# Two channel tiles interleaved on VectorE, with their operands in the free halves of PSUM banks, and VectorE taking one residual and one norm tile of the first half pair

## The chip, the cores and the metric

The kernel runs on one core of a Trainium2 chip. The metric is the device time of one execution in microseconds (us), the median over runs. A profile of one execution gives the start and the length of every instruction on each engine: TensorE (PE; PEld is its weight load), VectorE (DVE), ScalarE (ACT), GpSimd (POOL) and SyncE (SP), whose queue issues nearly all transfers.

## The reference, cut to what matters

Sixteen sequences of 256 tokens and 512 channels go through one attention-like recurrence (WKV) along the tokens and one feed-forward block with 4-bit weights and a low-rank addition, each behind a layer norm and added back to the input.

```python
x = x + wkv(time_decay, time_first, layernorm(x), ctx)
x = x + ffn(layernorm(x), ...)
# wkv, without its running maximum: w = -exp(time_decay), u = time_first
#   y_t = (aa + e^(u+k_t) v_t) / (bb + e^(u+k_t));  aa, bb = e^w aa + e^(k_t) v_t, e^w bb + e^(k_t)
w_up = ((w_up_q - 7.5) * scale).T        # scale repeated over blocks of 64
y1 = x1 @ w_up + b_up + x1 @ lora_a @ lora_b
y2 = relu(y1) @ w_down + b_down + relu(y1) @ lora_a2 @ lora_b2
```

## The kernel before, in words

The tokens are worked off in eight pairs of sequences (512 tokens each), and the feed-forward block of a pair is 16 hidden tiles (`HT`), each an `up` of 12 matmuls and a `down` of 12 (three products of high and low halves for each of four tiles of 128). The first pair is split in two half pairs, `FIRST` (columns 0 to 255) and `SECOND` (256 to 511). While the first half pair's 16 hidden tiles run, all weights are unpacked: ScalarE takes 7.5 off (`weight_centre`), GpSimd multiplies by the scale (`weight_scale`), TensorE turns it and adds the low-rank part into a PSUM bank (`weights(n)`), ScalarE and VectorE write the high and low halves (`weight_hi`, `weight_lo`). From the third unit on (the second half pair, then pairs 1 to 7) TensorE has only the matmuls. Each engine's order is written out by hand, and semaphores join them; SyncE's queue issues in order and waits in order.

Nothing of this starts before the first half pair's attention and second norm are done; that opening is what the change rewrites. Its layer norm row is formed by VectorE and GpSimd (`stats1`, `ln1`), ScalarE takes the exponential (`exp_k`), TensorE turns it into channel tiles (`turn_e`), four of them (`c` = 0 to 3, 128 channels each, 256 columns for a half pair). For a channel tile:

- ScalarE copies e scaled by alpha to `ea` (`exp_scaled`); VectorE forms the product `kv` with v (L1031), the running sum over `ea` (a scan and a one-column copy, L1018 and L1022) and the denominator `den` (L1040).
- ScalarE scales `kv` to `kva` (`kv_scaled`) and takes a first guess at minus the reciprocal of `den` (`seed`: a logarithm and an exponential, into `mix`); VectorE makes the sum over `kva`, then one refinement step in two instructions (L1061, L1063), then the numerator (L1075).
- GpSimd multiplies the two (`wkv`, L538) and takes the result off x (`residual`, L546); TensorE turns the sum back to token rows in `acc[0]` and `acc[1]` (`turn_x1_first`).

After the fourth tile VectorE takes the second norm's statistics (`norm_stats`), GpSimd forms its row (`ln2`), ScalarE applies it to both token tiles (`norm`, L742), TensorE turns the result (`turn_n`, L1402) and the first `up` starts. VectorE works the four tiles off one after another, and its loop is

```python
for c in range(KT):
    denominator(0, FIRST, c)
    finish(0, FIRST, c)          # sums, refine, numerator
```

PSUM has eight banks of 512 columns: `turn[0..1]`, `y1[0..1]`, `acc[0..3]`. In this stage only the columns 0 to 255 of the two `turn` banks are in use, and `acc[3]` is empty until `weights(3)`. `ea`, `kva`, `kv`, `past`, `den` and `mix` are in SBUF.

## Time and profile before

| what | value |
|---|---|
| median of 3 runs | 810.88 us (810.38 to 811.1) |
| the profiled execution | 811.27 us, its span 809.5 us, granted TensorE clock 1.0 |
| TensorE busy | 764.6 us, 94% of the span |
| VectorE, ScalarE, GpSimd busy | 546.9, 334.8 and 328.5 us |
| DMA | 54.68 MB, 68 GB/s over the span |
| work by the chain that ended last | PE 83%, DVE 7%, ACT 3%, POOL 3%, issue 3% |

The span counts from the first instruction; the 1.77 us between it and the time lie outside. A row of the timeline gives the start and the length of an instruction, then engine, line, operation, output<-inputs, and in brackets how long the engine had idled before it and what released it. Rows that merge several instructions carry xN.

### The profile page before, as it was taken

How to read it: one execution, taken by the hardware profiler on the slowest of the kernel's cores; microseconds unless marked ns; L12 is line 12 of the kernel's file. 1: busy time of each engine (PE TensorE's matmuls, PEld its weight loads, DVE VectorE, ACT ScalarE, POOL GpSimd, SP SyncE). 2: the span in 40 equal slices, each digit the busy share in tenths (PEclk: the TensorE clock that was granted, in tenths of full speed). 3: DMA queues.
4: the chain of work that ended last, by engine and by line, in shares of the span. 5: the costliest groups of instructions: out<-in, count | busy, mean ns of one | idle time of the engine just before them, and what ended most of it. 6: DMA issues, size and time to landing. Idle time of an engine off the chain costs nothing.

```text
span 809.5 us, 10866 instructions
## 1 busy us (share of the span) xinstructions
PE 764.6 (94%) x3708; PEld 634.3 (78%) x3708; DVE 546.9 (68%) x734; ACT 334.8 (41%) x588; POOL 328.5 (41%) x297
## 2 busy tenths in 40 slices
PE   1488889899999999999999999999999999999998
PEld 1487888898888888888888888888888888888886
DVE  6778589869974799459874798559965798530001
ACT  4577664544333442434333433443343433432121
POOL 4659644427332454217432453216422544211221
PEclk9999999999999999999999999999999999999999
DMA  7264432034100530042100430052101400010001
GB/s 227 80 201 141 121 87 71 27 97 139 53 0 6 177 104 0 0 146 87 52 0 25 156 104 0 0 174 74 37 0 45 150 13 0 0 53 0 1 2 52
DMA packets 34606, 54.68 MB, mean 68 GB/s; under 512 B 8112, under 2 KB 10160, under 8 KB 34576
## 3 DMA queue, kind: packets, MB, share of 16 engines
q1 hardware_dynamic: 34576, 54.32, 21.3%
q8 instruction: 14, 0.23, 0.1%
q14 instruction: 16, 0.13, 0.1%
HBM read 45.89 MB, written 8.42 MB: 67 GB/s over the span
## 4 chain that ended last, share of the span: by engine, by line
PE 83%; DVE 7%; ACT 3%; POOL 3%; issue 3%; DMA 0%; SPq 0%; DVEq 0%; POOLq 0%; ACTq 0%
PE y L1420 14%; PE y L1419 13%; PE acc L1437 13%; PE y L1417 13%; PE acc L1436 13%; PE acc L1435 13%; DVE past L1018 2%; POOL wq_dn L572 1%; PE acc L1359 1%; DVE den L1040 1%; DVE den L1063 1%; DMA x_odd<-in_lora_rows 0%; POOL x_even L546 0%; DVE den L1061 0%; DVE kv L1031 0%
## 5 line engine op out<-in xcount | busy, mean ns | idle before, releaser
L563 POOL TENSOR_TENSOR h_lo<-relu,h_hi 128x512 fp32r<-128x512 f32 (+1 forms) x137 | 177.9, 1299 | 368.5 <-ACT relu L790 350.1
L784 ACT ACTIVATE h_hi<-y,bias_up 128x512 fp32r<-128x512 f32 (+1 forms) x144 | 92.3, 641 | 321.1 <-PE y L1420 320.5
L1417 PE MATMUL y<-n_hi,up_hi 128*128 128x512 f32 (+1 forms) x576 | 213.2, 370 | 3.2 <-ACT relu L790 3.1
L1420 PE MATMUL y<-n_hi,up_lo 128*128 128x512 f32 (+1 forms) x576 | 215.1, 373 | 0.0
L1419 PE MATMUL y<-n_lo,up_hi 128*128 128x512 f32 (+1 forms) x576 | 213.4, 370 | 0.0
L1437 PE MATMUL acc<-h_lo,dn_hi 128*128 128x512 f32 (+1 forms) x576 | 213.2, 370 | 0.0
L1436 PE MATMUL acc<-h_hi,dn_lo 128*128 128x512 f32 (+1 forms) x576 | 212.7, 369 | 0.0
L1435 PE MATMUL acc<-h_hi,dn_hi 128*128 128x512 f32 (+1 forms) x576 | 212.1, 368 | 0.0
L1417 PEld LDWEIGHTS y<-n_hi,up_hi 128*128 128x128 f32 x576 | 108.8, 189 | 24.3 <-ACT relu L790 4.1
L1419 PEld LDWEIGHTS y<-n_lo,up_hi 128*128 128x128 f32 x576 | 108.8, 189 | 21.8
L1436 PEld LDWEIGHTS acc<-h_hi,dn_lo 128*128 128x128 f32 x576 | 108.3, 188 | 21.0
L1420 PEld LDWEIGHTS y<-n_hi,up_lo 128*128 128x128 f32 x576 | 108.8, 189 | 19.6
L1435 PEld LDWEIGHTS acc<-h_hi,dn_hi 128*128 128x128 f32 x576 | 108.3, 188 | 20.2
L1437 PEld LDWEIGHTS acc<-h_lo,dn_hi 128*128 128x128 f32 x576 | 108.3, 188 | 19.4
L790 ACT ACTIVATE relu<-y,bias_up 128x512 f32<-128x512 f32 (+1 forms) x144 | 91.5, 636 | 0.0
L1045 DVE RECIPROCAL den<-den 128x512 f32<-128x512 f32 x24 | 80.5, 3353 | 0.8
L1223 DVE SCALAR_TENSOR_TENSOR x_odd<-acc,bias_dn,x_odd 128x512 f32<-128x512 f32 x16 | 11.4, 751 | 86.1 <-PE acc L1437 86.1
L535 POOL TENSOR_TENSOR mix<-mix,den 128x512 f32<-128x512 f32 x28 | 44.4, 1584 | 57.9 <-DVE mix L1072 57.9
L1018 DVE TENSOR_TENSOR_SCAN past<-omega,ea 128x255 f32<-128x255 f32 x64 | 56.8, 923 | 0.0
L1018 DVE TENSOR_TENSOR_SCAN past<-omega,kva 128x255 f32<-128x255 f32 x64 | 48.4, 793 | 0.8
L722 ACT ACTIVATE kva<-kv,alpha 128x512 f32<-128x512 f32 (+1 forms) x36 | 24.3, 675 | 45.3 <-DVE kv L1031 45.1
L1156 DVE SCALAR_TENSOR_TENSOR past<-turn,past 128x512 f32<-128x512 f32 x7 | 4.8, 692 | 48.8 <-ACT past L770 48.8
(140 smaller groups left out, 733.3 us busy)
## 6 DMA issues: line engine op xcount, KB each, us to landing
vin<-in_ctx_t SPq DMA_DIRECT2D x28, 256.0 KB, 5.0
mix<-in_x_t SPq DMA_DIRECT2D x24, 256.0 KB, 3.2
wq_up<-in_q_up SPq DMA_DIRECT2D x16, 256.0 KB, 2.9
wq_dn<-in_q_dn SPq DMA_DIRECT2D x16, 256.0 KB, 3.2
x_odd<-in_x_t SPq DMA_DIRECT2D x16, 256.0 KB, 3.4
out<-x_even SPq DMA_DIRECT2D x16, 256.0 KB, 5.5
out<-x_odd SPq DMA_DIRECT2D x16, 256.0 KB, 5.5
bc<-scratch SPq DMA_DIRECT2D x6, 512.0 KB, 4.2
```

The source lines that it names most:

```text
L535: nc.gpsimd.tensor_tensor(mix[:, c, :], mix[:, c, :], den[:], ALU.mult).then_inc(wkv_done, 1)
L563: nc.gpsimd.tensor_tensor(h_lo[s][:, part], relu[:, relu_columns(js, i)], h_hi[s][:, part].bitcast(F32), ALU.subtract).then_inc(hlo_done, 1)
L784: nc.scalar.activation(h_hi[s][:, part], y1[i % 2][:, cols], ACT.Relu, bias=bias_up[:, i:i + 1]).then_inc(hhi_done, 1)
L790: nc.scalar.activation(relu[:, rpart], y1[i % 2][:, cols], ACT.Relu, bias=bias_up[:, i:i + 1]).then_inc(relu_done, 1)
L1018: nc.vector.tensor_tensor_scan(state[:, a + 1:a + SEQ], omega[:, c:c + 1].broadcast_to([P, SEQ - 1]), step[:, a:a + SEQ - 1], 0.0, ALU.mul ...
L1045: nc.vector.reciprocal(den[:], den[:]).then_inc(rec_done, 1)
L1417: nc.tensor.matmul(y1[i % 2][:, cols], up_hi[:, k, cut], n_hi[:, k, cols], start=(k == 0), stop=False)
L1419: nc.tensor.matmul(y1[i % 2][:, cols], up_hi[:, k, cut], n_lo[:, k, cols], start=False, stop=False)
L1420: last = nc.tensor.matmul(y1[i % 2][:, cols], up_lo[:, k, cut], n_hi[:, k, cols], start=False, stop=(k == KT - 1))
L1435: nc.tensor.matmul(bank, dn_hi[:, i, cut], hi, start=begins, stop=False, skip_group_check=js != ALL)
L1436: nc.tensor.matmul(bank, dn_lo[:, i, cut], hi, start=False, stop=False, skip_group_check=js != ALL)
L1437: last = nc.tensor.matmul(bank, dn_hi[:, i, cut], lo, start=False, stop=(i == HT - 1), skip_group_check=js != ALL)
```

## The change

For the first half pair only:

- VectorE's four channel tiles are interleaved: the product of tile c, half of the refinement of tile c-1, the running sum over e of tile c, the other half of the refinement and the numerator of c-1, the denominator and the second sum of c.
- The operands of that work move. `ea` and the guess go to the columns of the `turn` bank that the half pair does not use (`ea_of`), `kva` to `acc[3]` (`kva_of`), `kv` and `past` get both halves of their tiles, so that two channel tiles live at once. For `SECOND`, `ea` and the guess go to the free half of the `turn` bank too.
- Since a bank now holds the guess, `turn_e` of tile c+2 waits for the refinement of tile c (`ref_done`) instead of its denominator (`den_done`), `turn_e(SECOND, 3)` comes at hidden tile 3 instead of 2, and `weights(3)`, whose bank is `acc[3]`, comes behind `turn_x1_first(3)` and `turn_e(SECOND, 0)` and `(SECOND, 1)`.
- The last tile's multiplication and residual go from GpSimd to VectorE (`last_residual`), and the second of the two norm tiles goes from ScalarE to VectorE.
- The first weight tile's unpacking goes from VectorE (`dequantise`, one instruction) to ScalarE and GpSimd like the others; the first low-rank column part's low half goes from VectorE to GpSimd (`cols_low_first`).
- alpha and beta are made by ScalarE from one transfer that ScalarE's queue issues, instead of by GpSimd from two transfers of SyncE; omega stays on GpSimd.
- SyncE's issues are in another order: the low-rank rows, v and the second half pair's tokens ahead of the first weights.

```diff
+def other_half(js):
+    return columns(SECOND if js == FIRST else FIRST)
...
+def kv_columns(js, c):
+    return den_columns(js, c) if js == FIRST else columns(js)
...
+def past_columns(js, of_v):
+    return other_half(js) if js == FIRST and of_v else columns(js)
...
+        def ea_of(js, c):
+            return ea[:] if js == ALL else turn[c % 2][:, other_half(js)]
...
+        def kva_of(js, c):
+            return acc[3][:, den_columns(js, c)] if js == FIRST else kva[:, columns(js)]
...
             for j in FIRST:
                 load_mix(0, j)
-            sp.dma_start(par[:, 0, :], decay).then_inc(par_in, 16)
-            sp.dma_start(par[:, 1, :], first).then_inc(par_in, 16)
-            load_weights(0)
             sp.dma_start(rows_raw, lora_rows).then_inc(lora_in, 16)
             load_v(0, FIRST, 0)
-            load_cols(0)
             for j in SECOND:
                 load_mix(0, j)
+            load_cols(0)
+            load_weights(0)
+            load_v(0, FIRST, 1)
+            load_v(0, FIRST, 2)
             load_weights(1)
-            load_v(0, FIRST, 1)
+            load_v(0, FIRST, 3)
...
+            ln1(1, SECOND)
+            cols_low_first()
+            pool.wait_ge(cols_first, 1)
+            weight_scale(0)
             weight_scale(1)
             wkv(0, FIRST, 0)
+            residual(0, FIRST, 0)
             weight_scale(2)
-            residual(0, FIRST, 0)
             wkv(0, FIRST, 1)
-            ln1(1, SECOND)
-            weight_scale(3)
             residual(0, FIRST, 1)
             wkv(0, FIRST, 2)
             residual(0, FIRST, 2)
-            wkv(0, FIRST, 3)
-            residual(0, FIRST, 3)
+            weight_scale(3)
+            ln2(0, FIRST)
             weight_scale(4)
-            ln2(0, FIRST)
             weight_scale(5)
...
-            norm(0, FIRST, acc)
+            norm(0, FIRST, acc, FIRST[:1])
...
+            def last_residual(u, js, c):
+                dve.wait_ge(x_half[u], 16 * KT)
+                dve.wait_ge(num_done, KT * u + c + 1)
+                dve.wait_ge(ref_done, 2 * (KT * u + c) + 2)
+                dve.wait_ge(wkv_done, KT * u + c)
+                y = mix[:, js[0]:js[-1] + 1, c * P:(c + 1) * P]
+                nc.vector.tensor_tensor(y, y, den[:, den_columns(js, c)].rearrange("p (j t) -> p j t", t=P),
+                                        ALU.mult).then_inc(wkv_done, 1)
...
+            def norm(u, j, bank):
+                dve.wait_ge(ln2_done, u + 1)
+                nc.vector.tensor_scalar(xin[:, j, :], bank[j % 2][:], rstd2[:, j:j + 1], shift2[:, j:j + 1], ALU.mult,
+                                        ALU.add).then_inc(n_done, 1)
...
-            dequantise(0)
             split_rows()
             stats1(1, SECOND, [mix[:, j, :] for j in SECOND], SECOND)
-            dve.wait_ge(par_done, 2)
-            for c in range(KT):
-                denominator(0, FIRST, c)
-                finish(0, FIRST, c)
-                if c == 0:
-                    cols_lo(0)
+            product(0, FIRST, 0)
+            dve.wait_ge(omega_done, 1)
+            past_sums(0, FIRST, 0)
+            full_sums(0, FIRST, 0)
+            sums(0, FIRST, 0)
+            for c in range(1, KT):
+                product(0, FIRST, c)
+                refine_half(0, FIRST, c - 1)
+                past_sums(0, FIRST, c)
+                refine_rest(0, FIRST, c - 1)
+                numerator(0, FIRST, c - 1)
+                full_sums(0, FIRST, c)
+                sums(0, FIRST, c)
+            refine(0, FIRST, KT - 1)
+            numerator(0, FIRST, KT - 1)
+            last_residual(0, FIRST, KT - 1)
             weight_lo(0)
+            norm_stats(0, FIRST, acc)
             weight_lo(1)
-            norm_stats(0, FIRST, acc)
             denominator(1, SECOND, 0)
+            norm(0, 1, acc)
             cols_lo(1)
...
-            pe.wait_ge(den_done, 1)
+            pe.wait_ge(ref_done, 2)
             turn_e(FIRST, 2)
             pe.wait_ge(rows_done, 2)
             weights(0)
+            pe.wait_ge(ref_done, 4)
+            turn_e(FIRST, 3)
             turn_x1_first(0)
-            pe.wait_ge(den_done, 2)
-            turn_e(FIRST, 3)
             weights(1)
             turn_x1_first(1)
             weights(2)
             turn_x1_first(2)
-            weights(3)
             turn_x1_first(3)
             pe.wait_ge(e_done, JT)
-            pe.wait_ge(den_done, KT)
+            pe.wait_ge(ref_done, 2 * KT)
             turn_e(SECOND, 0)
             turn_e(SECOND, 1)
+            pe.wait_ge(pasta_done, 3 * KT)
+            weights(3)
```

VectorE's rows for the second channel tile (c = 1) of the first half pair, before; `den<-den,mix` are the two instructions of the refinement and `mix<-kv,beta,past` is the numerator:

```order
L1031 TENSOR_TENSOR kv<-turn,vin 128x256 [waits num_done,v_in1,ea_done]
L1018 SCALAR_TENSOR_TENSOR past<-omega,ea 128x255
L1022 COPY past<-ea 128x1
L1040 SCALAR_TENSOR_TENSOR den<-turn,beta,past 128x256 [waits pastb_done,par_done]
L1018 SCALAR_TENSOR_TENSOR past<-omega,kva 128x255 [waits den_done,kva_done]
L1022 COPY past<-kva 128x1
L1061 TENSOR_TENSOR den<-den,mix 128x256 [waits inv_done]
L1063 SCALAR_TENSOR_TENSOR den<-den,mix 128x256 [waits ref_done]
L1075 SCALAR_TENSOR_TENSOR mix<-kv,beta,past 128x2x128 [waits pasta_done,ref_done]
```

The same stretch on VectorE after the change, from the product of tile 1 to its second sum; `turn` as a scan's or a refinement's input is the free half of that bank, and `acc` is `kva`:

```order
L1066 TENSOR_TENSOR kv<-turn,vin 128x256 [waits v_first1,ea_done]
L1128 TENSOR_TENSOR den<-den,turn 128x256 [waits inv_done]
L1052 SCALAR_TENSOR_TENSOR past<-omega,turn 128x255 [waits den_done]
L1056 COPY past<-turn 128x1
L1135 SCALAR_TENSOR_TENSOR den<-den,turn 128x256 [waits ref_done]
L1151 SCALAR_TENSOR_TENSOR mix<-kv,beta,past 128x2x128 [waits pasta_done]
L1087 SCALAR_TENSOR_TENSOR den<-turn,beta,past 128x256 [waits pastb_done,beta_done]
L1052 SCALAR_TENSOR_TENSOR past<-omega,acc 128x255 [waits num_done,kva_done]
L1056 COPY past<-acc 128x1
```

The two refinement instructions and the numerator in this piece belong to tile 0, and they now stand between instructions of tile 1 instead of behind their own tile's sums.

TensorE's rows from `turn_x1_first(2)` to the first turn of the normed tiles, before; `acc<-ident,x_even` are the turns of x, `turn<-ident,mix` is `turn_e(SECOND, ...)`, and `acc<-ident,wq_dn` with the row behind it is `weights(3)`:

```order
L1394 MATMUL acc<-ident,x_even 128x128 [waits res_done]
L1394 MATMUL acc<-ident,x_even 128x128
L1359 MATMUL acc<-ident,wq_dn 128x128 [waits scaled]
L1359 MATMUL acc<-ident,wq_dn 128x128 x3
L1372 MATMUL acc<-rows,dn_lo 128x512 [waits cols_done]
L1394 MATMUL acc<-ident,x_even 128x128 [waits res_done]
L1394 MATMUL acc<-ident,x_even 128x128
L1379 MATMUL turn<-ident,mix 128x128 [waits den_done,e_done]
L1379 MATMUL turn<-ident,mix 128x128 x3
L1402 MATMUL y_0<-ident,x_odd 128x128 [waits n_done,wlo_done]
```

And the same stretch of TensorE after the change:

```order
L1483 MATMUL acc<-ident,x_even 128x128 [waits res_done]
L1483 MATMUL acc<-ident,x_even 128x128
L1483 MATMUL acc<-ident,x_even 128x128 [waits res_done]
L1483 MATMUL acc<-ident,x_even 128x128
L1468 MATMUL turn<-ident,mix 128x128 [waits ref_done,e_done]
L1468 MATMUL turn<-ident,mix 128x128 x3
L1448 MATMUL acc<-ident,wq_dn 128x128 [waits scaled,pasta_done]
L1448 MATMUL acc<-ident,wq_dn 128x128 x3
L1461 MATMUL acc<-rows,dn_lo 128x512 [waits cols_first]
L1491 MATMUL y_0<-ident,x_odd 128x128 [waits n_done,wlo_done]
```

`weights(3)` has moved from ahead of the last turn of x to behind the first two turns of the second half pair, next to the turn of the normed tiles.

## Rows read from the trace of the kernel before

**Rows 1.** Busy time by stretch; TensorE, its weight load, VectorE, ScalarE, GpSimd, clock, DMA.
```profile
0.00:32.76 32.76, 9.75 (x36) 7.39 (x36) 24.19 (x52) 16.47 (x32) 19.93 (x37) 1.00 0.53 171
40.04:105.00 64.96, 55.94 (x435) 52.91 (x434) 46.08 (x82) 44.97 (x97) 45.58 (x51) 1.00 0.53 156
200.00:809.50 609.50, 606.13 (x2603) 488.27 (x2601) 390.58 (x468) 220.81 (x357) 214.25 (x162) 1.00 0.16 51
```
**Rows 2.** The chain that ended last, 0 to 40 us: start, length, what.
```profile
1.65 0.42 SPq L384
...
3.54 3.95 DMA x_odd<-in_lora_rows
...
9.61 1.30 DVE st L1004 x2
...
32.77 0.49 PE acc L1394
...
38.36 0.66 PE y L1402 x2
```
**Rows 3.** The timeline of 4.9 to 10 us: first statistics, norm row, first scaled copy.
```profile
4.90 0.25 DVE L1010 BATCH_NORM_AGGREGATE mv<-st 128x2 f32<-128x6 f32 x2
...
5.71 0.20 POOL L513 TENSOR_TENSOR var<-mv,eps 128x2 f32<-128x2 f32 x1
...
9.65 0.47 ACT L715 ACTIVATE ea<-turn,alpha 128x256 f32<-128x256 f32 x1 [0.39 <-PE turn L1379]
```
**Rows 4.** The timeline of the first channel tile, VectorE and ScalarE.
```profile
11.21 0.42 DVE L1031 TENSOR_TENSOR kv<-turn,vin 128x256 f32<-128x256 f32 x1
11.55 0.68 DVE L1018 TENSOR_TENSOR_SCAN past<-omega,ea 128x255 f32<-128x255 f32 x1
...
12.39 0.48 DVE L1040 SCALAR_TENSOR_TENSOR den<-turn,beta,past 128x256 f32<-128x256 f32 x1
...
13.01 0.69 DVE L1018 TENSOR_TENSOR_SCAN past<-omega,kva 128x255 f32<-128x255 f32 x1
...
13.36 0.42 ACT L737 ACTIVATE mix<-mix 128x256 f32<-128x256 f32 x1
...
13.81 0.43 DVE L1061 TENSOR_TENSOR den<-den,mix 128x256 f32<-128x256 f32 x1
...
14.73 1.15 DVE L1075 SCALAR_TENSOR_TENSOR mix<-kv,beta,past 128x256 f32<-128x256 f32 x1
```
**Rows 5.** The timeline: GpSimd's scaling beside that numerator, and the last numerator and residual.
```profile
14.44 1.16 POOL L572 TENSOR_TENSOR wq_up<-wq_up,scales 128x512 f32<-128x512 f32 x1 [3.02 <-ACT wq_up L661]
...
30.55 0.48 DVE L1075 SCALAR_TENSOR_TENSOR mix<-kv,beta,past 128x256 f32<-128x256 f32 x1
...
31.98 0.73 POOL L546 TENSOR_TENSOR x_even<-x_even,mix 128x256 f32<-128x256 f32 x1
```
**Rows 6.** The timeline in the weight stage: GpSimd beside VectorE, and a wait of TensorE.
```profile
45.24 1.47 POOL L572 TENSOR_TENSOR wq_dn<-wq_dn,scales 128x512 f32<-128x512 f32 x1 [7.05 <-ACT wq_dn L661]
...
45.83 0.68 DVE L981 TENSOR_TENSOR up_lo<-acc,up_hi 128x512 fp32r<-128x512 f32 x1
...
57.24 1.29 DVE L1018 TENSOR_TENSOR_SCAN past<-omega,ea 128x255 f32<-128x255 f32 x1
...
62.30 0.66 PE L1359 MATMUL acc<-ident,wq_up 128*128 128x128 f32 x4 [1.72 <-POOL wq_up L572]
```
**Rows 7.** The timeline: a turn of one channel tile on TensorE.
```profile
22.47 0.64 PE L1379 MATMUL turn<-ident,mix 128*128 128x128 f32 x2
```
**Rows 8.** The timeline: weights(3) and its kind on TensorE and ScalarE.
```profile
29.50 0.58 ACT L677 ACTIVATE dn_hi<-acc 128x512 fp32r<-128x512 f32 x1
...
29.55 1.06 PE L1359 MATMUL acc<-ident,wq_dn 128*128 128x128 f32 x4
...
29.98 0.62 ACT L661 ACTIVATE wq_up<-wq_up 128x512 f32<-128x512 int32 x1
...
30.27 0.78 PE L1372 MATMUL acc<-rows,dn_lo 96*128 96x512 f32 x1
```

More of the change, by code:

```diff
@@ L33 @@
 CUT = HID // CUTS
-BY_DVE = 1
 EARLY = 4
@@ L246, in build @@
         bc_in = sem("bc_in")
+        v_first = [sem(f"v_first{c}") for c in range(KT)]
         v_in = [sem(f"v_in{s}") for s in range(2)]
@@ L737, in seed, with norm @@
                 nc.scalar.activation(place, place, ACT.Exp, scale=-1.0).then_inc(inv_done, 1)
-            def norm(u, js, bank):
+            def norm(u, js, bank, of):
                 act.wait_ge(ln2_done, u + 1)
-                for j in js:
+                for j in of:
                     nc.scalar.activation(xin[:, j, :], bank[j % 2][:], ACT.Identity, bias=shift2[:, j:j + 1],
@@ L864, in _ @@
                 if i == 8:
-                    norm(1, SECOND, turn)
+                    norm(1, SECOND, turn, SECOND)
                 if i in (9, 10):
@@ L1012, in scan @@
             def scan(state, step, js, c, done):
-                cols = columns(js)
-                for a in range(cols.start, cols.stop, SEQ):
+                for a in range(0, len(js) * P, SEQ):
                     nc.vector.tensor_tensor_scan(state[:, a + 1:a + SEQ],
@@ L1037, in denominator @@
                 else:
-                    dve.wait_ge(par_done, 3)
+                    dve.wait_ge(beta_done, 1)
                 dve.wait_ge(pastb_done, 3 * done + 3)
-                nc.vector.scalar_tensor_tensor(out=den[:, den_columns(js, c)], in0=turn[c % 2][:, cols], scalar=beta[:, c:c + 1],
-                                               in1=past[:, cols], op0=ALU.mult, op1=ALU.add).then_inc(den_done, 1)
+                nc.vector.scalar_tensor_tensor(out=den[:, den_columns(js, c)], in0=turn[c % 2][:, cols],
+                                               scalar=beta[:, c:c + 1], in1=past[:, past_columns(js, False)],
+                                               op0=ALU.mult, op1=ALU.add).then_inc(den_done, 1)
+            def denominator(u, js, c):
+                product(u, js, c)
+                past_sums(u, js, c)
+                full_sums(u, js, c)
             def invert(u, c):
```

162 lines of the change are left out of this document (95 added, 67 removed).

## The prediction

> **What bounds the kernel now.** I read the stretches first, then the chain of waits that ended last, then the timeline of the first 40 us. The stretches show three regimes [rows 1]. From 200 us on TensorE is busy 606.1 of 609.5 us, so that time saved before it is kept to the end, and nothing there is touched. In the weight stage (40 to 105 us) TensorE is busy 55.9 of 65 us. In the opening, up to 32.76 us, it is busy 9.75 us only, and VectorE 24.2: the opening is a latency chain, and VectorE is on it. The chain says where [rows 2]: a transfer of low-rank rows (3.54 plus 3.95), VectorE's statistics, VectorE's channel tiles with GpSimd between them, the last turn of x at 32.77, the first turn of the normed tiles at 38.36. What counts is when that last row starts. The weight stage is paced by its own steps (each load of a weight waits for the turn of an earlier one), so it should start earlier by as much.
>
> The profiled execution took 811.27 us, 0.39 over the median of 810.88; I sum against it and take 0.39 off at the end. What these three runs can tell from no change is about 0.2%, 1.6 us.
>
> **Start of the first channel tile.** Before, the product started at 11.21 [rows 4], behind VectorE's own work: the rows came at 3.54 + 3.95 = 7.49, their split took until 9.61 (2.12), the second half's statistics until 11.21 (1.60) [rows 2]. Now the rows are the third issue, at 1.65, where a small transfer stood. With the same 3.95 they land at 5.60, and VectorE is free at 5.60 + 2.12 + 1.60 = 9.32; the unpacking it loses lay in the wait for the rows and counts nothing. The product also needs ScalarE's scaled copy, which ended at 9.65 + 0.47 = 10.12. Its source, GpSimd's norm row, started at 5.71, although the statistics were done at 4.90 + 0.25 = 5.15 (the second of two lies in that row) [rows 3]: a power for the recurrence's constants was in front. With those constants loaded first by another queue the row can start near 5.25, and the copy ends near 9.65. So the product starts at 9.65, 1.56 earlier. Bounds: 10.12 if the norm row gains nothing (+0.47), 9.35 if all is early. alpha and beta are four tiny instructions on ScalarE; no row shows one, but even at the 0.47 of a 256-column copy each they end 1.9 us after the transfer, while ScalarE still waits for the norm row.
>
> **The four tiles.** The first tile stays serial: 11.21 to 13.81 is 2.60 [rows 4], so tile 1 starts at 12.25. A round of the new order, by starts: product 0.34 (11.21 to 11.55), half of the refinement 0.35 (0.43 less the 0.08 that neighbours overlap), scan with its copy 0.80 (13.01 to 13.81), rest of the refinement 0.46 (half of 13.81 to 14.73), numerator 0.48, denominator 0.40, second scan with copy 0.80: 3.63 us. Before, ScalarE's two-step guess stood in the open in each tile; now its 0.9 us (two instructions as the one at 13.36) lie beside VectorE's next sums and product.
>
> The numerator has two prices: 1.15 beside GpSimd's scaling and 0.48 alone [rows 4, 5]. The first ended at 15.88, 0.28 after GpSimd's 15.60: an instruction with all operands in SBUF seems to wait for GpSimd's. One with a PSUM operand does not: 0.68 in the middle of a scaling [rows 6]. So scans and refinements from a bank should keep their short times; the numerator, from SBUF, should not. Laying GpSimd's new order beside VectorE's, the numerators of tiles 0, 1 and 3 meet a `weight_scale` and that of tile 2 does not. Hence two rounds of 4.30 and one of 3.63: 12.25 + 12.23 = 24.48. Tile 3's denominator is done 0.80 before that, its guess 0.87 later, at 24.55; refinement 0.92, numerator 1.15, then the two instructions taken from GpSimd at 0.44 each: 27.50. TensorE's last turn of x then starts at 27.55, against 32.77: 5.22 earlier. Bounds: no numerator meets GpSimd, 2.0 better; the fourth too, 0.7 worse.
>
> No row has a scan or refinement from PSUM. The nearest speak for no or little extra: product with a PSUM input 0.42, refinement from SBUF 0.43; denominator with one 0.48, numerator without 0.48 [rows 4, 5]. The bounds are 0 and 0.06 each; over the 16 full-size ones on the path I take half, 0.5 us.
>
> The Trainium skill speaks against this placement ("VectorE: DVE Perf Modes", the section on the TRN2 errata): it gives VectorE a fixed 58 cycles per instruction from SBUF and 120 from PSUM, 62 cycles more, 0.065 us at the 0.96 GHz stated there. For 24 moved instructions (8 scans, 8 copies, 8 refinements) that makes an estimated 1.5 us, and the forecast would be 808.4 instead of 807.4. The rows of product and refinement above do not show it.
>
> **From the last turn of x to the normed tiles.** Before 32.77 to 38.36, 5.59 us, through statistics, GpSimd's row and ScalarE's two norm instructions [rows 2]. The change halves the last, but puts another chain beside it. `weights(3)` now stands on TensorE behind the last turn of x, and ScalarE's own order still has `weight_hi(3)` and a `weight_centre` ahead of the scaled copy that VectorE's `denominator(1, SECOND, 0)` needs, which stands ahead of VectorE's norm tile. So: 27.55 + 0.49 (turn of x) + 1.06 (four turns, as the four of 29.55) + 1.50 (`weights(3)`, 29.55 to 31.05) = 30.60; ScalarE 0.48 (29.50 to 29.98) and 0.62: 31.70 [rows 8]; copy 0.47 [rows 3]: 32.17; denominator 1.66 (11.21 to 12.87) [rows 4]: 33.83; norm tile 0.68, priced like 128x512 from PSUM [rows 6]: 34.51; with 0.14 to the turn: 34.65. The old path, one norm tile shorter, would end at 27.55 + 5.59 - 0.68 = 32.46 and no longer counts. This tail is 7.10 against 5.59: it gives 1.51 back. First turn: 34.65 against 38.36, 3.71 earlier. Bounds on the tail: 0.6 better if TensorE's turns overlap as closely as they issue, 0.7 worse if GpSimd's `weight_scale(3)` is late.
>
> **In the weight stage.** One scan over `ea` took 1.29 beside GpSimd [rows 6]; from a bank it should take 0.69. On the chain it stood ahead of ScalarE's guess, a weight step and TensorE's wait of 1.72 at 62.30. I credit 0.25, with bounds 0 and 0.6. The two turns of the second half pair that now wait for a refinement cost nothing as long as TensorE waits there for a weight anyway; uncovered, the first costs up to 0.6.
>
> **Sum.** 5.22 - 1.51 - 0.50 + 0.25 = 3.46 us earlier. 811.27 - 3.46 = 807.81, less 0.39: 807.4.
>
> **Rivals.**
> - *Part of the gain only* (0.3 to 2.2 us; about 809.6): all numerators meet GpSimd (0.7), the norm row starts as before (0.5), PSUM costs 0.06 (0.5) or more, and nothing in the weight stage. For it: each is in the bounds. Against: all must fall together.
> - *The weight stage absorbs it* (about 810.9, no change): an early start is met by weights that are not ready. For: `weights(3)` moves only about 0.5 us earlier in time, from 31.05 to 30.60. Against: the next weights need TensorE only behind the first `up`, and the loads are issued by turns that move too.
> - *Slower: the new ring is in the open* (about 813.5). The turn of tile c+1 may start only when tile c-1 is refined, not when its denominator is done. Then come TensorE's 0.64 [rows 7] and ScalarE's copy 0.47, with waits 1.2 us, ahead of the next product. VectorE covers this with numerator, denominator and sums (0.48 + 0.40 + 0.80 = 1.68). If TensorE is held in `weights(0)` by GpSimd's new first jobs, or ScalarE by a centring (0.62) and a `weight_hi` (0.58) ahead of the copy, cover is lost. To come out slower, each of three rounds must lose (3.46 + 1.6) / 3 = 1.7 us over what I sum; at 2.0 lost it is 813.5 by 6.0 - 3.46. For: both engines work in order. Against: by my times the copy of tile 2 is ready some 1 us before it is wanted.
> - *A larger gain* (about 805.3): no numerator meets GpSimd, and the tail's turns overlap.
>
> **How the numbers follow.** The forecast gets 0.60, its own range 806.0 to 808.9; the part gain 0.19, the absorbed one 0.07, slower 0.08, the larger gain 0.06. The range from 805.2 to 810.0 takes in the forecast, the larger gain's middle and most of the part gain. Faster by over 0.2% means below 809.26: 0.60 + 0.06 + 0.09 of the part gain, 0.75. The same: the other 0.10 of it and the 0.07, 0.17. Slower 0.08.
>
> **What would show it.** The first product should start near 9.65, and its row at tile 1 near 12.25. Numerators should show 1.15 beside a scaling and 0.48 without; scans from PSUM 0.68 to 0.74 even beside one. The last turn of x should start near 27.6 and the first normed turn near 34.7, behind VectorE's norm tile, with ScalarE waiting for `weights(3)`. The gap between the two traces should be the same at 45 and at 200 us. I am wrong if VectorE idles for the copy in tiles 2 and 3 (the ring), if the first normed turn is early but the turns at 100 us are not (absorbed), or if scans from a bank are long.

## The result and the profile after

The changed kernel took 804.06 us, the median of 4 runs (803.25 to 805.63), against 810.99 (810.38 to 812.14) for the kernel before on the same chip: a ratio of 0.9915 with a 95% interval of 0.9896 to 0.9934. It is faster by 6.9 us, where 3.5 were forecast; the time lies below the forecast's range. The profiled execution of after took 803.25 us (span 801.5), 8.02 less than that of before.

The first view is the stretches, with the columns of [rows 1]: the opening up to the first turn of the normed tiles, and the rest from 200 us.

```profile
0.00:32.75 32.75, 10.93 (x43) 8.52 (x43) 24.38 (x62) 18.96 (x40) 18.98 (x38) 1.00 0.63 189
200.00:801.50 601.50, 598.17 (x2568) 481.83 (x2567) 383.34 (x461) 217.35 (x351) 209.81 (x158) 1.00 0.15 49
```

The normed tiles' first turn now stands at 32.75, about where the last turn of x stood before (32.77). In that time VectorE works as much as in [rows 1], 24.38 us against 24.19, and more of what is needed is done: its instructions are shorter. From 200 us on TensorE is busy 598.17 of 601.5 us, as solidly as in [rows 1], so that all that was won lies in front.

The second view is the chain that ended last, start, length and what, in the first 35 us.

```profile
1.65 5.51 DMA x_odd<-in_lora_rows
...
14.83 0.70 PE turn L1468 x2
15.56 0.45 ACT turn L752
...
16.34 0.38 ACT turn L775
...
25.88 0.69 PE acc L1483 x2
26.57 0.85 PE turn L1468 x4
27.43 0.85 PE acc L1448 x4
...
28.75 0.60 ACT dn_hi L714
...
31.88 0.73 DVE x_odd L1171
32.75 0.66 PE y L1491 x2
```

It begins with the same low-rank rows as [rows 2], issued at 1.65 instead of 3.54, but they took 5.51 instead of 3.95. The ring of TensorE and ScalarE (14.83, 15.56, 16.34) is now on the chain between the tiles. Behind the last turn of x at 25.88 it goes the way that the prediction described: four turns of the second half pair, `weights(3)`, ScalarE, VectorE's denominator, VectorE's norm tile.

The third view is the timeline of VectorE and GpSimd in the channel tiles, and of TensorE, VectorE and ScalarE behind them, as in [rows 4, 5, 8]: start, length, engine, line, operation.

```profile
13.06 0.41 DVE L1066 TENSOR_TENSOR kv<-turn,vin 128x256 f32<-128x256 f32 x1
13.39 0.41 DVE L1128 TENSOR_TENSOR den<-den,turn 128x256 f32<-128x256 f32 x1
13.72 0.68 DVE L1052 TENSOR_TENSOR_SCAN past<-omega,turn 128x255 f32<-128x255 f32 x1
14.03 2.22 POOL L612 TENSOR_TENSOR wq_up<-wq_up,scales 128x512 f32<-128x512 f32 x2 [0.20 <-ACT wq_up L698]
14.37 0.41 DVE L1135 SCALAR_TENSOR_TENSOR den<-den,turn 128x256 f32<-128x256 f32 x1
14.70 0.65 DVE L1151 SCALAR_TENSOR_TENSOR mix<-kv,beta,past 128x256 f32<-128x256 f32 x1
...
18.05 0.48 DVE L1151 SCALAR_TENSOR_TENSOR mix<-kv,beta,past 128x256 f32<-128x256 f32 x1
18.49 1.04 POOL L612 TENSOR_TENSOR wq_dn<-wq_dn,scales 128x512 f32<-128x512 f32 x1 [0.69 <-ACT wq_dn L698]
...
18.85 0.67 DVE L1052 TENSOR_TENSOR_SCAN past<-omega,acc 128x255 f32<-128x255 f32 x1
...
19.49 0.42 DVE L1066 TENSOR_TENSOR kv<-turn,vin 128x256 f32<-128x256 f32 x1
20.10 0.42 DVE L1128 TENSOR_TENSOR den<-den,turn 128x256 f32<-128x256 f32 x1 [0.20 <-ACT turn L775]
...
22.47 0.69 DVE L1052 TENSOR_TENSOR_SCAN past<-omega,acc 128x255 f32<-128x255 f32 x1 [0.18 <-issue]
...
23.53 1.04 POOL L612 TENSOR_TENSOR wq_dn<-wq_dn,scales 128x512 f32<-128x512 f32 x1
23.93 0.92 DVE L1151 SCALAR_TENSOR_TENSOR mix<-kv,beta,past 128x256 f32<-128x256 f32 x1
...
35.00 0.41 PE L1509 MATMUL y<-n_hi,up_lo 128*128 128x256 f32 x1
35.21 0.41 PE L1506 MATMUL y<-n_hi,up_hi 128*128 128x256 f32 x1
...
64.89 0.68 DVE L1052 TENSOR_TENSOR_SCAN past<-omega,turn 128x255 f32<-128x255 f32 x1
...
66.24 0.39 ACT L773 ACTIVATE turn<-den 128x256 f32<-128x256 f32 x1 [0.25 <-DVE den L1087]
```

The products of tiles 1, 2 and 3 start at 13.06, 16.31 and 19.49. Scans and refinements from a bank take 0.67 to 0.69 and 0.41 to 0.42, inside GpSimd's scalings too (14.37, 18.85). The numerator, whose operands are all in SBUF, takes 0.65 or 0.92 where it runs into a scaling, and 0.48 where it starts 0.44 ahead of one (18.05). The matmuls of the first `up` start 0.21 us apart at 35.00 and 0.12 apart at 35.99.

Marks of the two executions (start in us; "predicted" from the prediction's own sums):

| mark | before | predicted | after |
|---|---|---|---|
| first product | 11.21 | 9.65 | 10.87 |
| product of tile 1 | 16.62 | 12.25 | 13.06 |
| last turn of x | 32.77 | 27.55 | 25.88 |
| first turn of the normed tiles | 38.36 | 34.65 | 32.75 |
| ScalarE's first hidden tile | 43.04 | | 36.73 |
| its eighth | 77.92 | | 69.94 |
| its 129th | 719.50 | | 711.54 |

The lead is 5.61 us at the normed tiles, 6.31 at the first hidden tile, 7.98 at the eighth, and 7.96 at the 129th. So the weight stage, for which 0.25 had been credited, gave 1.7 more, and nothing came or went behind it.

### The profile page after: what moved, and what is told of

It reads as the page before. It is cut to its first block, busy times and chain, and to the rows that moved or that the text cites. A ratio compares the mean times of both kernels' runs of the same rounds, so it can differ in the third digit from the quotient of the medians.

```text
span 801.5 us, 10866 instructions
## 1 busy us (share of the span) xinstructions
PE 763.3 (95%) x3708; PEld 633.3 (79%) x3708; DVE 541.0 (68%) x735; ACT 333.9 (42%) x592; POOL 320.7 (40%) x293
## 4 chain that ended last, share of the span: by engine, by line
PE 84%; DVE 7%; issue 3%; ACT 2%; DMA 2%; POOL 1%; SPq 1%; DVEq 0%; POOLq 0%; ACTq 0%
PE y L1509 14%; PE y L1508 14%; PE acc L1526 14%; PE acc L1525 14%; PE y L1506 13%; PE acc L1524 13%; DVE past L1052 2%; DMA wq_dn<-in_q_dn 1%; DMA x_odd<-in_lora_rows 1%; PE acc L1448 1%; ACT dn_hi L714 1%; DVE den L1135 0%; DVE den L1128 0%; DVE den L1087 0%; DVE kv L1066 0%
## 5 line engine op out<-in xcount | busy, mean ns | idle before, releaser
L1052 DVE TENSOR_TENSOR_SCAN past<-omega,ea 128x255 f32<-128x255 f32 x56 | 49.6, 925 | 0.0
L1052 DVE TENSOR_TENSOR_SCAN past<-omega,kva 128x255 f32<-128x255 f32 x60 | 46.2, 809 | 0.3
L761 ACT ACTIVATE kva<-kv,alpha 128x512 f32<-128x512 f32 (+1 forms) x32 | 22.3, 695 | 38.0 <-DVE kv L1066 37.8
```

What stands on the lines that cost most here:

```text
L1052: nc.vector.tensor_tensor_scan(state[:, a + 1:a + SEQ], omega[:, c:c + 1].broadcast_to([P, SEQ - 1]), step[:, a:a + SEQ - 1], 0.0, ALU.mul ...
```

## The experiments

Ratios are to the kernel before, run beside it on the same chip, with 95% intervals; e1 to e4, e5 to e8 and e9 to e12 were run together. Four spans of each trace are compared: the start of the first product; from it to the last turn of x ("tiles", 15.01 us in after); from there to the first turn of the normed tiles ("tail", 6.87); and the growth of the lead over before between the first and the eighth hidden tile ("stage", 1.67).

**e1, the changed kernel again.** No edit.

> The changed kernel once more, untouched, as the reference of this set. Ratio to the kernel before 0.991 to 0.992 (6.5 to 7.5 us faster). In its profile the last turn of x should start near 25.9 us, the first turn of the normed tiles near 32.75 us, and the shift against the kernel before should stop growing at the eighth hidden tile. One theory for part of the extra gain is TensorE's clock: if the first up changes from 0.21 us to 0.12 us between matmuls at another place than near 35.5 us, the time should move with it by some tenths of a us.

804.10 us (803.97 to 804.84), ratio 0.9911 (0.9895 to 0.9928). First product 10.34, tiles 15.01, tail 6.86, stage 1.97. Tiles and tail repeat to 0.01 us; what varies is the start (in all the runs but e8 the first product started between 9.96 and 11.81; see e8), and two effects of TensorE's pace. The stretches of e1 from 30 to 40 us and from 130 to 140 us, columns as in [rows 1], bear on them:

```profile
30.00:40.00 10.00, 7.49 (x44) 7.20 (x44) 7.28 (x16) 6.91 (x17) 2.16 (x3) 1.00 0.27 78
130.00:140.00 10.00, 8.19 (x56) 7.98 (x56) 9.72 (x13) 4.28 (x9) 6.29 (x6) 0.83 0.00 0
```

The first is the pace of the first `up`: in e1 its matmuls start 0.21 us apart from the second on, 34.25 to 36.39, and the next ones, from 38.11, 0.12 apart; in after the change comes half-way. The second is a dip: the granted clock is 0.83 from 130 to 140 us, that is, part of the stretch at the lower of the two levels (1.2 of 2.4 GHz), and 0.92 us of the lead are lost between the 16th and the 33rd hidden tile. TensorE was as busy in the same stretch of e7 (8.18 of 10 us) with a clock of 1.00. Such a dip of about the same size stands in the traces of e2 to e5 and e11 and not in the others, so it belongs to the execution.

**e2, order undone.** The four tiles serial again, the operands still in the banks.

```diff
             for c in range(1, KT):
+                refine(0, FIRST, c - 1)
+                numerator(0, FIRST, c - 1, True)
                 product(0, FIRST, c)
-                refine_half(0, FIRST, c - 1)
                 past_sums(0, FIRST, c)
-                refine_rest(0, FIRST, c - 1)
-                numerator(0, FIRST, c - 1)
                 full_sums(0, FIRST, c)
```

> The changed kernel with VectorE's four channel tiles of the first half pair one after another again, operands still in PSUM. Theory ORDER (the gain of the opening comes from hiding ScalarE's guess behind the next tile): a tile costs about 4.3 us instead of 3.2, the last turn of x starts 3 to 4 us later (near 29.5) and the time rises by about 3.5 us against the changed kernel. Theory PLACE (the gain comes from operands in PSUM that do not take turns with GpSimd): less than 1 us later, since only the guess of about 0.8 us less the sums that cover it comes into the open.

807.08 us (806.02 to 807.80), 0.9941 (0.9924 to 0.9957), 2.98 more than e1. Tiles 18.02 (3.01 longer), tail 6.86, stage 2.06. The timeline of the first tiles:

```profile
13.72 0.42 DVE L1128 TENSOR_TENSOR den<-den,turn 128x256 f32<-128x256 f32 x1 [0.21 <-ACT turn L775]
...
14.39 1.04 POOL L612 TENSOR_TENSOR wq_up<-wq_up,scales 128x512 f32<-128x512 f32 x1 [0.19 <-ACT wq_up L698]
14.63 1.08 DVE L1151 SCALAR_TENSOR_TENSOR mix<-kv,beta,past 128x256 f32<-128x256 f32 x1
...
19.09 1.03 DVE L1151 SCALAR_TENSOR_TENSOR mix<-kv,beta,past 128x256 f32<-128x256 f32 x1
19.11 0.72 POOL L578 TENSOR_TENSOR x_even<-x_even,mix 128x256 f32<-128x256 f32 x1
```

The refinement waits for ScalarE's guess in the open (0.21), and three of the four numerators are long. The first (1.08) runs into a scaling; the second and third (1.03 each) meet GpSimd's residual, which starts only 0.02 and 0.03 behind them. So the new order hides the guess and also shortens the numerators: the four take 3.62 us here and 2.53 in after, 1.09 of the 3.01.

**e3, place undone for the first half pair.** Interleaved as in after, `ea`, the guess and `kva` in SBUF.

```diff
         def ea_of(js, c):
+            if js == FIRST:
+                return ea[:, den_columns(js, c)]
             return ea[:] if js == ALL else turn[c % 2][:, other_half(js)]
...
-            return acc[3][:, den_columns(js, c)] if js == FIRST else kva[:, columns(js)]
+            return kva[:, den_columns(js, c)] if js == FIRST else kva[:, columns(js)]
```

> The changed kernel with the interleaved order kept, but the scaled copy, the guess and the scaled product of the first half pair in SBUF tiles. Theory PLACE: scans and refinements that run beside GpSimd grow from 0.68 and 0.42 us to 1.1 to 1.3 us; GpSimd is busy about 10 us of the 12.5 us from 12.5 us on, so the last turn of x starts 2 to 4 us later and the time rises by as much. Theory ORDER: durations stay as they are and the time stays within 0.7 us of the changed kernel.

807.68 us (805.53 to 810.34, 10 runs), 0.9945 (0.9932 to 0.9958). Tiles 19.24 (4.23 longer), tail 6.86, stage 1.85. Its timeline beside GpSimd:

```profile
14.11 1.26 POOL L605 TENSOR_TENSOR dn_lo<-up_lo_place,dn_lo 32x512 fp32r<-32x512 f32 x1
14.37 1.28 DVE L1130 TENSOR_TENSOR den<-den,ea 128x256 f32<-128x256 f32 x1
15.45 2.48 POOL L614 TENSOR_TENSOR wq_up<-wq_up,scales 128x512 f32<-128x512 f32 x2
15.57 1.52 DVE L1054 TENSOR_TENSOR_SCAN past<-omega,ea 128x255 f32<-128x255 f32 x1
...
17.06 1.15 DVE L1137 SCALAR_TENSOR_TENSOR den<-den,ea 128x256 f32<-128x256 f32 x1
```

The same three instructions took 0.41, 0.68 and 0.41 from a bank. Each ends behind GpSimd's: the refinement at 15.65, 0.28 after GpSimd's 15.37; the scan at 17.09, 0.54 after the first of the two scalings, which ended at 16.55; the rest of the refinement at 18.21, 0.28 after 17.93. So the banks keep VectorE out of GpSimd's way, and undoing this costs the tiles more than undoing the order (4.23 against 3.01). The Trainium skill ("SBUF — State Buffer", the section on the two separate sides) says that a VectorE operation with two SBUF inputs and a GpSimd operation that reads SBUF share a port pair as a lock, the later one waiting for the whole of the other; these rows agree with it, and those of after (14.37, 18.85) show that one input from PSUM is enough to stay out.

**e4, place undone for the second half pair.** `ea` back to SBUF for `SECOND`, the guess back to `mix`.

```diff
         def ea_of(js, c):
+            if js == SECOND:
+                return ea[:, columns(js)]
             return ea[:] if js == ALL else turn[c % 2][:, other_half(js)]
...
-                if js == ALL:
+                if js != FIRST:
                     act.wait_ge(pastb_done, 3 * (KT * u + c))
```

As there is one `ea` again, its copy also waits again for the sums of the tile before (the last two changed lines), as in before.

> The changed kernel with the second half pair's scaled copy and guess back in SBUF; the first half pair untouched. This tells where the 1.7 us come from that the changed kernel gains between the first and the eighth hidden tile (shift 6.31 to 7.98 us), of which I had credited 0.25. Theory PLACE: the opening stays as it is (first turn of the normed tiles near 32.75 us), the scan of the third channel tile and the refinements show 1.15 to 1.3 us again, and the shift at the eighth hidden tile falls back by 1.0 to 1.7 us. Rival (the stage gains because loads and weights stand otherwise to each other after an earlier start): the shift still grows to about 8 us and the time stays within 0.4 us.

806.45 us (805.99 to 806.83), 0.9937 (0.9921 to 0.9954), 2.35 more than e1. Tiles 15.01, tail 7.77 (0.91 longer), stage −0.08. Its timeline, in the tail and in the weight stage:

```profile
29.89 1.56 DVE L1063 TENSOR_TENSOR_SCAN past<-omega,ea 128x255 f32<-128x255 f32 x1
...
66.07 1.19 DVE L1063 TENSOR_TENSOR_SCAN past<-omega,ea 128x255 f32<-128x255 f32 x1
...
67.93 0.42 ACT L784 ACTIVATE mix<-den 128x256 f32<-128x256 f32 x1 [0.75 <-DVE den L1098]
```

The scan in the tail takes 1.56 instead of 0.68, which is the 0.9; and the lead no longer grows in the weight stage, where in e1, e2 and e3 it grows by 1.97, 2.06 and 1.85. This one edit turns the growth off, so the free half of the bank for `SECOND` is its cause. One part of it can be followed. In after the lead grows by 0.78 from the seventh to the eighth hidden tile, in e4 by nothing. Ahead of that step stands the scan of the fourth channel tile of `SECOND`: 1.19 here (66.07), as in before, and 0.68 in after (64.89). ScalarE's guess waits for the denominator behind that scan 0.75 here and in before, and 0.25 in after (66.24). The lines of before:

```profile
72.09 1.19 DVE L1018 TENSOR_TENSOR_SCAN past<-omega,ea 128x255 f32<-128x255 f32 x1
...
73.95 0.42 ACT L735 ACTIVATE mix<-den 128x256 f32<-128x256 f32 x1 [0.75 <-DVE den L1040]
```

**e5, `weights(3)` ahead of the last turn of x.** Its bank, `acc[3]`, is free once the last sum over `kva` is done.

```diff
+            pe.wait_ge(pasta_done, 3 * KT)
+            weights(3)
             turn_x1_first(3)
             pe.wait_ge(e_done, JT)
             pe.wait_ge(ref_done, 2 * KT)
             turn_e(SECOND, 0)
             turn_e(SECOND, 1)
-            pe.wait_ge(pasta_done, 3 * KT)
-            weights(3)
```

> The changed kernel with weights(3) put ahead of the last turn of x, as soon as the second sum of tile 3 has read its bank. Theory TAIL (the stretch from the last turn of x to the normed tiles is set by weights(3), ScalarE's half of it and the denominator ahead of VectorE's norm tile): the scaled copy of the second half pair moves some 2.4 us up, the norm tile starts about 1.5 us earlier, and the stretch shrinks from 6.87 to about 5.3 us. Rival: the norm row sets it (statistics, GpSimd), then nothing moves by more than 0.3 us.

801.91 us (801.12 to 802.35), 0.9890 (0.9873 to 0.9906). Tiles 15.18, tail 5.14 (1.73 shorter), stage 2.50. The timeline of e5 around `weights(3)`:

```profile
25.59 0.60 ACT L714 ACTIVATE dn_hi<-acc 128x512 fp32r<-128x512 f32 x1 [0.60 <-PE acc L1461]
...
30.49 0.66 PE L1491 MATMUL y<-ident,x_odd 128*128 128x128 f32 x2 [3.65 <-DVE x_odd L1171]
```

`weights(3)` ends ahead of the last turn of x, and `dn_hi`, at 28.75 in after, starts at 25.59. The tail of 7.1 was in the prediction, and its cause is the one that stands there: the place of `weights(3)`. The intervals of e5 and e1, which ran beside different runs of before, still lie over each other, so the gain is shown by the tail and not yet by the ratio.

**e6, e5 and the norm tile ahead of the denominator of the second half pair** (`cols_lo(1)` behind the low halves).

```diff
-            denominator(1, SECOND, 0)
             norm(0, 1, acc)
-            cols_lo(1)
+            denominator(1, SECOND, 0)
```

> As the run before, and VectorE's norm tile ahead of the second half pair's first denominator, with the low half of a low-rank column part behind the normed tiles. Theory TAIL: norm tile at the norm row, stretch about 4.7 us instead of 6.87, but the low halves of the normed tiles wait up to 0.5 us behind the denominator: 1.6 to 2.0 us faster than the changed kernel. Rival: the denominator, now later, delays the second half pair's chain and the weight stage gives it back.

801.93 us (800.90 to 802.42), 0.9893 (0.9876 to 0.9909). Tail 4.66, 0.48 shorter again, first hidden tile 0.88 earlier than in e5; but the stage gave 1.56, not 2.50, and the lead at the eighth hidden tile is 10.32 against 10.38. What is won on this path, the weight stage takes back, and the traces show where: up to the third hidden tile e6 leads e5 by 0.76, at the fourth by nothing (8.04 against 8.10). In between ScalarE waits for a weight's transfer:

```profile
48.06 0.63 ACT L698 ACTIVATE wq_dn<-wq_dn 128x512 f32<-128x512 int32 x1 [1.35 <-DMA wq_dn<-in_q_dn]
```

In e5 the same instruction starts at 47.99, behind a wait of 0.88. The weight comes no earlier for the earlier start.

**e7, TensorE kept busy.** Sixteen more turns behind `weights(3)`, which repeat those of `turn_e(SECOND, 1)`.

```diff
             weights(3)
+            for _ in range(8):
+                for j in SECOND:
+                    nc.tensor.transpose(turn[1][:, j * P:(j + 1) * P], mix[:, j, P:2 * P], ident[:])
```

> The changed kernel with TensorE turning the same second-half tile eight more times (16 matmuls of 128 columns, results the same) in its idle stretch ahead of the normed tiles. Theory CLOCK: the up starts with 0.12 us between matmuls instead of 0.21, the first hidden tile comes 0.5 to 1.0 us earlier after the first turn (4.0 to 4.7 us now), and the time falls by 0.4 to 1.0 us. Rival: what is gained there is lost later (the shift at the eighth hidden tile is the same), since GpSimd and ScalarE set the pace of the first hidden tiles.

802.83 us (801.79 to 804.45), 0.9909 (0.9892 to 0.9925). Tail 6.86, stage 1.70. The timeline of TensorE:

```profile
27.84 3.20 PE L1567 MATMUL turn<-ident,mix 128*128 128x128 f32 x16
32.08 0.41 PE L1491 MATMUL y<-ident,x_odd 128*128 128x128 f32 x2 [1.05 <-DVE x_odd L1171]
...
33.71 0.28 PE L1508 MATMUL y<-n_lo,up_hi 128*128 128x256 f32 x1
33.83 0.28 PE L1509 MATMUL y<-n_hi,up_lo 128*128 128x256 f32 x1
```

The turns of the normed tiles take 0.41 instead of 0.66, the first `up` runs at 0.12 us a matmul from its second on, and the first hidden tile follows the normed turn by 3.20 us, against 4.68 before, 4.69 in e1 and 3.98 in after. That is the price of the slow turns and the slow first `up`: 1.5 us. The whole is not shown to be faster than e1 by its ratio, since the intervals lie over each other.

**e8, the rows later.** The second half pair's tokens and v ahead of the low-rank rows, its statistics ahead of the split.

```diff
-            sp.dma_start(rows_raw, lora_rows).then_inc(lora_in, 16)
-            load_v(0, FIRST, 0)
             for j in SECOND:
                 load_mix(0, j)
+            load_v(0, FIRST, 0)
+            sp.dma_start(rows_raw, lora_rows).then_inc(lora_in, 16)
             load_cols(0)
...
-            split_rows()
             stats1(1, SECOND, [mix[:, j, :] for j in SECOND], SECOND)
+            split_rows()
```

> The changed kernel with the second half pair's tokens loaded ahead of the low-rank rows, and VectorE's statistics of them ahead of the split of the rows. This is for the step on the start: the first product came at 10.2 to 10.9 us in the changed kernel where I summed 9.65, because the rows took 5.5 us to land and not 3.95. Theory LANDING: VectorE idles less ahead of the rows and the first product starts 0.5 to 1.2 us earlier, with the time falling by as much. Rival: the transfers share the engines, so the sum of the landings is what counts, and the product stays within 0.3 us.

804.87 us (804.46 to 805.17), 0.9925 (0.9909 to 0.9942). First product 11.63, tiles 15.04, tail 6.86, stage 1.23. The timeline of VectorE:

```profile
9.53 0.76 DVE L997 CAST rows<-x_odd 96x512 fp32r<-96x512 f32 x2 [1.16 <-DMA x_odd<-in_lora_rows]
```

The statistics end at 8.38 and VectorE still waits 1.16 for the rows. The start did not move forward: issued 1.41 us later (3.06), the rows took 6.45 us to land (9.51), and the first product came 0.8 us behind that of after, which lies inside the spread of the other runs. The statistics in front with the rows still issued at 1.65 was not run.

The rows do not always set the start. Issued at 1.65 in all the other runs of this opening, they landed between 5.62 (e6) and 8.10 (e3). Where they landed at 6.19 or later, the product followed by 3.7 to 3.8 us. In e5, e6, e7 and e9 they landed by 5.81, near the 5.60 of the prediction, and VectorE then waited 0.54 for ScalarE's scaled copy, so that the product started at 9.99 to 10.18. The line of e5:

```profile
10.17 0.43 DVE L1066 TENSOR_TENSOR kv<-turn,vin 128x256 f32<-128x256 f32 x1 [0.54 <-ACT turn L752]
```

**e9, the last residual on GpSimd again.**

```diff
-            numerator(0, FIRST, KT - 1)
-            last_residual(0, FIRST, KT - 1)
+            numerator(0, FIRST, KT - 1, True)
...
             weight_scale(3)
+            wkv(0, FIRST, 3)
+            residual(0, FIRST, 3)
```

> The changed kernel with the last tile's multiplication and residual back on GpSimd, behind its scaling for weights(3). On VectorE the two take 0.42 and 0.43 us by the profile of the changed kernel, on GpSimd 0.73 each with a hop: if that stands in the open (theory OWN STEP) the last turn of x starts 0.5 to 0.9 us later and the time rises by that. Rival: GpSimd's residual runs beside VectorE's weight_lo, and the tail waits for ScalarE anyway, so nothing beyond 0.3 us shows at the first turn of the normed tiles.

804.24 us (803.83 to 805.85), 0.9925 (0.9908 to 0.9941). Tiles 15.74 (0.73 longer), tail 6.86. VectorE's two instructions (0.42 and 0.43) in place of GpSimd's two of 0.73 (24.27 and 25.14 in e9, behind a wait of 0.36) are worth 0.7.

**e10, both norm tiles on ScalarE again.**

```diff
-            norm(0, FIRST, acc, FIRST[:1])
+            norm(0, FIRST, acc, FIRST)
...
-            norm(0, 1, acc)
             cols_lo(1)
```

> The changed kernel with both norm tiles on ScalarE again. In the changed kernel ScalarE's norm tile starts at 30.63 us and takes 0.77, VectorE's runs from 31.80 to 32.60 behind a denominator; with both on ScalarE they would end near 32.1. Theory TAIL: the move to VectorE buys nothing in the changed order, the first turn of the normed tiles comes 0.3 to 0.5 us earlier with it undone. Rival (my sum): VectorE's tile saves about a norm instruction, so undoing costs 0.3 to 0.7 us.

803.46 us (802.54 to 803.93), 0.9911 (0.9894 to 0.9927). Tiles 15.01, tail 6.33, 0.54 shorter. ScalarE's pair in its timeline:

```profile
30.07 1.43 ACT L780 ACTIVATE x_odd<-acc,shift,rstd 128x512 f32<-128x512 f32 x2
```

In this order the norm tile on VectorE does not halve anything: it stands behind the denominator, and ScalarE has done both by 31.50, when in after VectorE's only starts at 31.80. The ratio is e1's, so only the tail is shown.

**e11, e5 and twelve of e7's turns** (`range(6)` behind the turns of the second half pair).

> weights(3) early (2.2 us below the changed kernel by its own) together with twelve more turns of a second-half tile in TensorE's idle stretch ahead of the normed tiles. If the two gains add (the clock high from the first up on), 3.0 to 3.6 us below the changed kernel, some 10.0 to 10.5 us below the kernel before; if the shorter idle stretch already serves the clock, no more than 2.5 us below the changed kernel.

802.27 us (800.44 to 803.60), 0.9886 (0.9870 to 0.9903). Tail 5.14. The timeline of TensorE:

```profile
31.75 0.41 PE L1491 MATMUL y<-ident,x_odd 128*128 128x128 f32 x2 [1.43 <-DVE x_odd L1171]
...
33.43 0.55 PE L1506 MATMUL y<-n_hi,up_hi 128*128 128x256 f32 x1 [0.61 <-DVE n_lo L1177]
```

The two gains did not add. The normed turns ran fast, but behind waits of 1.43 and 0.61 us the first `up` ran slow again, at 0.21 us a matmul from 33.78 to 36.13, and the first hidden tile followed the normed turn by 4.68 us, as without the turns.

**e12, e6 and ten such turns** (`range(5)`).

> As the run before, with VectorE's norm tile ahead of the denominator and ten more turns. By the two runs on weights(3) and the norm tile the weight stage took back what the norm tile gave, so 0 to 0.4 us against the run before; if the clock was what hid the gain there, up to 0.7 us faster.

801.21 us (800.56 to 801.60), 0.9879 (0.9862 to 0.9895): the lowest ratio of all, 0.0032 under e1's, some 2.6 us; the two intervals touch at 0.9895. First hidden tile 8.82 us ahead of before, the eighth 9.74. Its interval lies over those of e5, e6 and e11, so the added turns are not shown to bring anything beyond `weights(3)`.

## Why the prediction was right in direction and wrong in size

The mechanism that was forecast is at work, and the time moved the way that was forecast. Two steps failed by their size, both by too little gain: the price of a round of the four tiles, and the credit for the weight stage. The start failed the other way by 1.22, which hid part of the miss. The profiled gain is 8.02; the sum was 3.46. The terms, as predicted and as read from after (+ is later):

| step of the prediction | predicted | measured | difference |
|---|---|---|---|
| start of the first tile | 9.65 | 10.87 | +1.22 |
| the four tiles, first product to last turn of x | 17.90 | 15.01 | −2.89 |
| surcharge of PSUM operands | +0.50 | 0 | −0.50 |
| last turn of x to normed turn | 7.10 | 6.87 | −0.23 |
| normed turn to first hidden tile (before: 4.68) | no change | 3.98 | −0.70 |
| in the weight stage | −0.25 | −1.67 | −1.42 |

The differences come to −4.52, and 3.46 + 4.52 = 7.98, the lead at the eighth hidden tile.

- **Start.** The order of events was right (rows, split, second statistics, product); the duration of the transfer was not. The prediction took 3.95 us from one row; it took 5.51 here, and 3.97 to 6.45 in the other runs that issue it at 1.65. The second bound, ScalarE's copy, was priced a little short as well: it was to end near 9.65, ended at 9.77 in after and at 9.96 to 10.15 in the four runs where it set the start. Why the transfer took longer stays open. The DMA engines were busy 0.93 of its time in after and 0.79 in before, but 0.94 in e7, where it took 4.16.
- **The four tiles.** This step failed by its size, the largest of all, and by more than its bound (2.0 better): the serial first tile took 2.19 for 2.60, the three rounds 10.08 for 12.23, the end behind them 2.74 for 3.07. Its mechanism holds: the numerator pays beside GpSimd (0.65, 0.92, and three of four in e2), and operations from a bank do not. Two prices of the rounds were wrong. First, the clean round: 3.63 was summed from [rows 4], with 0.80 for a scan and its copy, which there contains the wait for ScalarE's guess (13.01 to 13.81), 0.46 for half a refinement, and 0.48 for a numerator, its length and not its advance. In after the scan and its copy advance VectorE by 0.65 (13.72 to 14.37) and half a refinement by 0.33 (13.39 to 13.72): product 0.33, refinement 0.66, two scans 1.30, numerator 0.40, denominator 0.40 make 3.09, 0.54 less per round. Second, which numerators meet a scaling: laid out by order, three; by time, the first started 0.67 us into the scaling and lost 0.17, the second started 0.44 ahead of one and lost nothing, the last lost 0.44. The third round lost 0.5 for ScalarE (waits of 0.20 at 20.10 and 0.18 at 22.47, with their gaps). The rival *A larger gain* (805.3, no numerator meets GpSimd), which had a chance of 0.06, comes nearest, but it is not what happened either: two numerators met GpSimd, and the shorter round and the weight stage were in no rival.
- **PSUM.** No surcharge is to be seen: scan 0.67 to 0.69 against 0.68 and 0.69 from SBUF, refinement 0.41 to 0.42 against 0.43. The half of the bound was too much. By the rule of the Trainium skill that was weighed ("VectorE: DVE Perf Modes", the section on the TRN2 errata), each moved instruction would by estimate be 0.065 us longer; the trace disagrees, and the measurement decides.
- **The tail** was right: 6.87 against 7.10, by the chain that the prediction gave. e5 shows that the place of `weights(3)` makes 1.73 of it, e10 that the norm tile moved to VectorE makes 0.54 of it.
- **TensorE's pace** was in no term. In before (40.39 to 42.52) and in e1 the first `up` runs at 0.21 us a matmul; in after it changes to 0.12 half-way, which brings the first hidden tile 0.70 forward. How much of that reaches the end is not shown: e1, without it but with its first product 0.53 earlier, leads by 8.11 at the eighth hidden tile, after by 7.98. That the two profiles differ by 8.0 and the medians by 6.9 has a plainer reason: the profiled execution of after lies 0.81 under its median, that of before 0.28 over its own.
- **In the weight stage.** This step failed too. 0.25 was credited with a bound of 0.6; 1.67 came, and 0.92 to 2.50 in the other runs with `SECOND` in the banks. The prediction priced one scan (1.29 to 0.69, [rows 6]) and credited 0.25 of its 0.6. But the second half pair has four tiles, and in more than one of them ScalarE's guess waits for VectorE's denominator, with ScalarE's next weight step queued behind it: before, it waited 1.33 at 59.19 and 0.75 at 73.95; after, 0.68 at 52.04 and 0.25 at 66.24. The second of these goes with 0.78 of the gain (e4). That such waits carry the rest was not shown; that the gain comes from the place of `SECOND`'s operands was, by e4.
- **Rivals.** *The new ring is in the open*: it is on the chain now, but costs VectorE only some 0.5 us in the third round, not the 1.7 per round that it needed. *The weight stage absorbs it*: the opposite came for this change; the absorption exists, though, and e6 shows it at work on a further 0.88: a weight's transfer that lands no earlier.

By part, from undoing one at a time: order 3.0 us, the first half pair's place 4.2 (both on the tiles), the second half pair's place 0.9 in the tail and 2.0 in the stage, the last residual 0.7; the norm tile −0.5. They overlap, because the order also moves numerators out of GpSimd's way; undoing order and place together was not run.

## What to carry to other kernels

A price taken from a row's start to the next row's start contains whatever the next one waited for; before such a price is multiplied by rounds, it should be checked against a place where the same two rows follow each other with no wait. Where VectorE and GpSimd work side by side, count for each VectorE operation whether all its inputs lie in SBUF, and lay the two engines' times, not their orders, beside each other. An operand move that is priced at one place can pay at its repetitions in the paced stage behind as well, so that stage needs its own sum. The length of one early transfer, read once, is one draw: the same one took 3.97 to 6.45 us in the runs of this opening.

## What was not expected of the hardware

- A refinement or numerator with both inputs in SBUF that runs into a GpSimd operation ends 0.28 us after it: numerator 15.88 behind 15.60 in [rows 4, 5], 24.85 behind 24.57 in after, 15.71 behind 15.43 in e2, refinement 15.65 behind 15.37 in e3. The longer scan (0.68 alone) ends 0.54 after it: 73.28 behind 72.74 in before, 67.26 behind 66.71 in e4. Starting 0.02 us ahead did not keep a numerator out (19.09 in e2), starting 0.44 ahead did (18.05 in after).
- One transfer, the low-rank rows, landed 3.95 us after its issue before, 5.51 in after, and 3.97 to 6.45 in the other runs that issue it at the same time; where it lands at 6.19 or later, the first product follows by some 3.7 us, and so does everything behind it.
- TensorE ran 256-column matmuls 0.21 us apart (1.2 columns per ns) for the whole first `up` of e1, where it had waited 4.04 us ahead of the normed turns, although the granted clock from 30 to 40 us reads 1.00; it ran them 0.12 apart in e7, where it had made sixteen turns and then waited 1.05 and 0.37. In e11, after twelve turns and waits of 1.43 and 0.61, they were 0.21 apart again.
